# Turning the rows of the second norm of group 0 with VectorE blocks and a DRAM scratch instead of TensorE transposes

## The chip, the cores and the metric

The kernel runs on one core of a Trainium2 chip. The metric is the time of one execution on the device in microseconds (us). The program gives TensorE (PE), VectorE (DVE), ScalarE (ACT), GpSimd (POOL) and SyncE (SP) a written instruction stream each; the engines meet only through semaphores. SP and ACT also issue the DMAs.

## The reference

For each of 2 samples of 1024 tokens and 256 features (all float32):

```python
h = film(rmsnorm(x, norm1_w), cond, film1_w, film1_b)   # x*rsqrt(mean(x*x)+eps)*w, then *(1+scale)+shift
Q, K, V = h @ q_w + q_b, h @ k_w + k_b, h @ v_w + v_b
attn = softmax(Q @ K.T * D**-0.5)
x = x + (attn @ V) @ proj_w + proj_b
h = film(rmsnorm(x, norm2_w), cond, film2_w, film2_b)
out = x + gelu(h @ mlp_w1 + mlp_b1) @ mlp_w2 + mlp_b2    # hidden width 1024, exact gelu
```

`scale` and `shift` are one row per sample, made from `cond @ film_w + film_b`.

## The kernel before

The 2048 tokens are 16 tiles of 128; four tiles are a group. Every product is made of three passes with operands split into a high and a low part (`HI`, `LO`), so each normed operand is copied to its high part on POOL (`high_columns`) and its low part is subtracted on DVE (`low_columns`).

The stages are: the first norm and the projections of the four groups; attention over 16 steps, one tile of queries each; the MLP over the four groups. The first MLP products are mixed into the end of attention.

**One step t of attention.** PE makes `scores(t)` (12 products of 512 columns, line 785) and then `attention(t-4)` (24 products of 256 columns, line 859). On DVE the step is, in this order: `row_maximum(t)` (lines 652, 655), `crossed_lo(t-3)` (line 677), `add_attention(t-4)` (lines 683, 686), in steps 4 to 11 one film product (line 530, from the film weights of the second norm and the condition rows, both kept in SBUF) and after every fourth of them the coefficients (lines 539, 542), then `turn_blocks(t)`, a transpose of 32x32 blocks of the probabilities (line 672). ACT issues the store of the turned block to the DRAM tensor `crossing` (`store_turned(t-1)`, line 448), then makes `crossed_hi(t-3)` (line 436), then the exponentials `exp(t)` (line 425). SP reads the stored block back, in four DMAs that put the 32-row blocks across the partitions (`keys_first`, line 237). POOL, released by each `crossed_lo`, adds a bias to a residual row (line 341) and then, in its positions 0 to 3 and 6 to 9, splits a chunk of an MLP weight (lines 321 and 323). POOL's position p is released by `crossed_lo(p)`, that is in DVE's step p+3.

PE waits, before `attention(t-4)`, for `crossed_lo(t-4)` of DVE's step t-1; and before `scores(t)` for `exp(t-2)`.

**The second norm of group 0**, inside attention. ACT squares two rows in step 8 and two in step 9 (line 458), POOL makes the inverse root (lines 283, 286) in its position 6, DVE makes the normed rows in steps 11 and 12, two each (`normed_rows`, line 550), PE transposes them in step 13 (`transpose_rows(GROUPS, 4)`, 8 transposes of 128x128, line 777), ACT scales the columns out of PSUM at the end of step 14 (line 383), POOL copies the high part (line 291), and DVE's low part comes ahead of `row_maximum(15)` (d=0) and after `add_attention(11)` (d=1) in step 15 (line 573). The buffer `xn` holds the condition rows before it holds normed rows.

**The second norms of groups 1 to 3** already go another way: DVE turns `xn` in 32x32 blocks (`turn_rows`, line 559), SP stores the result to the DRAM tensor `rows_crossing` and reads it back in four DMAs, and ACT scales the columns out of SBUF (line 470).

Of the kernel before, what the change touches and what calls it, by code (L numbers as in the profile page):

```python
# [28 lines left out]
F32 = mybir.dt.float32  # L29
# [18 lines left out]
def film_block_kernel(nc, x, vectors, rows, qk_weights, vp_weights, k_w, film1_wT, film2_wT, out_bias,  # L48
# [7 lines left out]
    GT = 4  # L56
# [13 lines left out]
    with ctx:  # L70
# [42 lines left out]
        def weight(width):  # L113
# [6 lines left out]
        QK_END, VP_END = DT * (D + KW), at[0]  # L120
        film_wT = [weight(2 * D).rearrange("p t n -> p (t n)").rearrange("p (k d) -> p k d", d=D) for _ in range(2)]
        cond_rows = [keys_first[:, 0, :, :, :].rearrange("p a k n -> p (a k n)")[:, 0:B * D].rearrange(
            "p (r n) -> p r n", n=D), xn[:, 0:B, :]]
        turned = [turned_even[:, :], raw[:, VP_END:VP_END + N]]
        w1_raw, w2_raw = raw[:, 0:DT * H], raw[:, 0:HT * D]
        turned_rows = raw[:, 0:GT * D]
        columns_first = raw[:, GT * D:2 * GT * D].rearrange("p (a d j n) -> p a d j n", a=QT, d=DT, j=GT)
        flat_probs = probs[:, :, :].rearrange("p a n -> p (a n)")
        bv_wide = flat_probs[:, 0:DT * P].rearrange("p (t n) -> p t n", t=DT)
        wk = flat_probs[:, 256:256 + DT * D].rearrange("p (t n) -> p t n", t=DT)  # L130
# [61 lines left out]
        @block.sync  # L192
        def _(sp):
            def load(dst, src, done):
                sp.dma_start(dst, src).then_inc(done, 16)  # L195

            def load_x(g):
                b, t = divmod(g * GT, KT)
                load(x_rows[:, g * GT:(g + 1) * GT, :], x_v[:, b, t:t + GT, :], x_in[g])

            load(x_rows[:, 0:GT // 2, :], x_v[:, 0, 0:GT // 2, :], x_half_in)
            load(x_rows[:, GT // 2:GT, :], x_v[:, 0, GT // 2:GT, :], x_in[0])
            for e in range(DT):
                load(qk_raw[:, e, :], qk_weights[:, e, :], wqk_in[e])
            load(vcol[:, :], vectors, vec_in)
            load(cond_rows[0], rows[0:B, :].partition_broadcast(P), wide_in)
            load(film_wT[0], film1_wT, film_in[0])
            load(raw[:, QK_END:VP_END], vp_weights, wvp_in)
            load_x(1)
            load(wk, k_w, k_in)  # L210
            load(bias_rows[:, :, :], rows[B:B + 2, :].partition_broadcast(P), k_in)
            load(add_row[:, :, :], out_bias.partition_broadcast(P), rows_in)
            load_x(2)
            load_x(3)
            load(film_wT[1], film2_wT, film_in[1])

            sp.wait_ge(addrow_done, 1)
            load(w1_raw.rearrange("p (t n) -> p t n", t=DT), mlp_w1, w1_in)
            sp.wait_ge(coef_ready, B)
            sp.wait_ge(xT_done, GROUPS)  # L220
            load(cond_rows[1], rows[0:B, :].partition_broadcast(P), wide_in)

            for t in range(TILES):
                if 5 <= t < 9:
                    sp.wait_ge(mlp_ready, t - 4)
                    load(w2_raw[:, (t - 5) * 512:(t - 4) * 512].rearrange("p (t n) -> p t n", n=D),
                         mlp_w2[:, (t - 5) * 2:(t - 4) * 2, :], w2_in[t - 5])
                if t == 0:
                    sp.wait_ge(first_half_out, 16)
                else:  # L230
                    sp.wait_ge(turned_out[t % 2], 16 * (t // 2 + 1))
                if t >= 2:
                    sp.wait_ge(probsT_ready, t - 1)
                for q in range(QT):
                    if t == 0 and q == QT // 2:
                        sp.wait_ge(turned_out[0], 16)
                    sp.dma_start(
                        keys_first[q * Q:(q + 1) * Q, t % 2, :, :, :].rearrange("p a k n -> p a (k n)"),
                        crossing[t, :, q * KT * Q:(q + 1) * KT * Q].rearrange("(a p) n -> p a n", p=Q),
                    ).then_inc(keys_in[t % 2], 16)  # L240

            def cross_rows(g):
                sp.wait_ge(rows_turned, g)
                sp.dma_start(rows_crossing[g, :, :], turned_rows).then_inc(rows_out, 16)
                sp.wait_ge(rows_out, 16 * g)
                sp.wait_ge(h_done, DT * (GROUPS + g))
                for q in range(QT):
                    sp.dma_start(
                        columns_first[q * Q:(q + 1) * Q, :, :, :, :].rearrange("p a d j n -> p a (d j n)"),
                        rows_crossing[g, :, q * GT * DT * Q:(q + 1) * GT * DT * Q].rearrange("(a p) n -> p a n", p=Q),  # L250
                    ).then_inc(columns_in, 16)

            def store_rows(g):
                b, first = divmod(g * GT, KT)
                for j, end in ((0, 2), (2, 3), (3, 4)) if g == GROUPS - 1 else ((0, 2), (2, 4)):
                    sp.wait_ge(rows_done, TILES + g * GT + end)
                    sp.dma_start(out_v[:, b, first + j:first + end, :],
                                 x_rows[:, g * GT + j:g * GT + end, :]).then_inc(stored, 16)

            cross_rows(1)  # L260
            cross_rows(2)
            store_rows(0)
            cross_rows(3)
            for g in range(1, GROUPS):
                store_rows(g)
            sp.wait_ge(stored, 16 * (TILES // 2 + 1))

        @block.gpsimd
        def _(pool):
# [69 lines left out]
            for t in range(TILES):  # L339
                pool.wait_ge(probsT_ready, t + 1)  # L340
                pool.tensor_tensor(x_rows[:, t, :], x_rows[:, t, :], add_row[:, 0, :], ALU.add  # L341
                                   ).then_inc(residual_ready, 1)
                if t == 0:
                    pool.wait_ge(w1_in, 16)
                if t < 4:
                    split_w1(t)
                if 6 <= t < 10:
                    pool.wait_ge(w2_in[t - 6], 16)
                    split_w2(t - 6)
                if t == 6:  # L350
                    inverse_rms(GROUPS)
                if t == 11:
                    high_columns(GROUPS, 0)
                if 10 <= t < 10 + GT:
                    pool.wait_ge(xn_done, TILES + GT)
                    second_bias(t - 10)
                if t == 12:
                    inverse_rms(GROUPS + 1)
# [10 lines left out]
        def _(act):  # L369
# [80 lines left out]
            def squares_after(g, tiles=range(GT), place=lambda j: xn[:, j, :]):  # L450

                act.wait_ge(rows_done, g * GT + GT)
                if g <= 1:
                    act.wait_ge(xT_done, g + GROUPS)
                else:
                    act.wait_ge(rows_turned, g - 1)
                for j in tiles:
                    last = act.activation(place(j), x_rows[:, ds(g * GT + j, 1), :].rearrange("p t n -> p (t n)"),
                                          ACT.Square, accum_out=sumsq[:, ds(g * GT + (TILES + j), 1)])
# [2 lines left out]

            def columns_after(g):
                act.wait_ge(h_ready, g * DT + DT * GROUPS)
                if g == 0:
                    columns(GROUPS, 1, slice(0, 1), 4)
                else:
                    act.wait_ge(columns_in, 16 * QT * g)
                    for d in range(DT):
                        act.activation(h_full[:, d, :].rearrange("p (j a n) -> p j a n", j=GT, a=QT),  # L470
                                       columns_first[:, :, d, :, :].rearrange("p a j n -> p j a n"), ACT.Identity,
                                       bias=coef[:, 1, g // 2, DT + d:DT + d + 1],
                                       scale=coef[:, 1, g // 2, d:d + 1]).then_inc(h_done, 1)

            squares_place = [h_full[:, 0, D:2 * D], h_full[:, 1, 0:D], h_full[:, 1, D:2 * D], xn[:, GT - 1, :]]
            for t in range(TILES):
                if t > LAG:
                    store_turned(t - 1)
# [6 lines left out]
                exp(t)  # L485
                if t in (0, LAG - 1):
                    store_turned(t)
                if t in (8, 9):
                    squares_after(0, (2 * t - 16, 2 * t - 15), lambda j: squares_place[j])
                if t == TILES - 2:  # L490
                    columns_after(0)

# [33 lines left out]
        def _(dve):  # L526
# [26 lines left out]
            def turn_rows(g):  # L553

                dve.wait_ge(xn_done, TILES + GT * (g + 1))
                dve.wait_ge(mlp_ready, 8)
                if g > 1:
                    dve.wait_ge(rows_out, 16 * (g - 1))
                dve.transpose(turned_rows.rearrange("p (q d j n) -> p d j q n", q=QT, d=DT, j=GT),
                              xn[:, :, :].rearrange("p j (d q n) -> p d j q n", d=DT, q=QT)).then_inc(rows_turned, 1)  # L560

            def squares(g):
# [126 lines left out]
            for t in range(TILES):  # L689
# [19 lines left out]
                if LAG <= t < LAG + 2 * DT * B:  # L709
# [4 lines left out]
                    film_products(1, b, lambda n: h_full[:, 0, 0:D], (k,))  # L714
                    if k == 2 * DT - 1:
                        coefficients(1, b)
                if t in (TILES - 5, TILES - 4):
                    normed_rows(GROUPS, 0, range(2) if t == TILES - 5 else range(2, GT))
                if t == TILES - 1:
                    low_columns(GROUPS, slice(0, GW), (1,))  # L720
                if t >= LAG:
# [49 lines left out]
        def _(pe):  # L771
# [112 lines left out]
            for t in range(3, TILES):  # L884
                scores(t)
                if t >= LAG:
                    attention(t - LAG)
                if t == TILES - 3:
                    transpose_rows(GROUPS, 4)

            def hidden(g, m, before=True):
                n = g * HT + m
# [100 lines left out]
```

## Time and profile before

| | us |
|---|---|
| median of 3 runs | 229.39 (228.8 to 229.43) |
| the profiled execution | 229.35 |
| its span in the trace | 227.5 |
| what lies around the span | 1.85 |

| engine | busy us | share of the span |
|---|---|---|
| PE | 215.7 | 95% |
| DVE | 151.6 | 67% |
| ACT | 111.1 | 49% |
| POOL | 72.3 | 32% |

The trace is of one execution. The page of the profile gives busy times over the whole span; the chain of waits follows the work that ended last back from the end; the timeline lists one engine's instructions in order, with the idle time ahead of an instruction and what ended it in brackets.

### The profile page before, as it was taken

What the parts mean: (1) busy time and instruction counts of PE and PEld (TensorE: products, weight loads), DVE (VectorE), ACT (ScalarE), POOL (GpSimd) and SP (SyncE); (2) the same over time, 40 slices, a digit from 0 to 9 for tenths busy, and PEclk for the clock granted to TensorE, in tenths of its full rate; (3) what the DMA queues carried; (4) which work ended last, traced back from release to release, by engine and by line L of the source; (5) the groups of instructions that cost most, each with busy time, mean ns of one, the idle gap of its engine ahead of it and who ended that gap; (6) DMA issues with size and microseconds to landing.
All of it is one profiled execution on the core that took longest, in us unless ns stands there. A gap on an engine that the chain in (4) does not pass through costs nothing.

```text
span 227.5 us, 3463 instructions
## 1 busy us (share of the span) xinstructions
PE 215.7 (95%) x1260; PEld 188.1 (83%) x1260; DVE 151.6 (67%) x292; ACT 111.1 (49%) x207; POOL 72.3 (32%) x102
## 2 busy tenths in 40 slices
PE   0898999999999999999999999999999999999994
PEld 0677888897799999999999999888788878889993
DVE  0499875589799998899988973148624852445222
ACT  3157655334633355433368860494449444644440
POOL 1565763001366314752445316046004500200000
PEclk9999999999999999999999999999999999999999
DMA  5994001046866777763566462000610061002002
GB/s 166 339 411 194 3 0 46 0 156 198 274 207 215 250 231 251 232 201 119 173 221 209 133 192 79 3 0 0 225 54 0 6 218 53 3 0 92 0 3 92
DMA packets 18161, 29.86 MB, mean 131 GB/s; under 512 B 2144, under 2 KB 12128, under 8 KB 18016
## 3 DMA queue, kind: packets, MB, share of 16 engines
q1 hardware_dynamic: 15696, 21.25, 29.3%
q10 hardware_dynamic: 2448, 8.39, 9.8%
q8 instruction: 10, 0.16, 0.3%
q14 instruction: 7, 0.06, 0.1%
HBM read 17.58 MB, written 12.06 MB: 130 GB/s over the span
## 4 chain that ended last, share of the span: by engine, by line
PE 78%; DVE 12%; DMA 3%; ACT 2%; issue 2%; SPq 1%; ACTq 1%; DVEq 0%
PE psum L785 34%; PE psum L859 19%; PE psum L914 9%; PE psum L906 5%; PE psum L912 5%; DMA raw<-in_film_wT_dram 3%; PE psum L803 3%; ACT probs L425 2%; PE psum L797 2%; DVE row_max L652 2%; PE psum L777 1%; DVE x_rows L750 1%; SPq L195 1%; DVE raw L672 1%; DVE probsT L677 1%
## 5 line engine op out<-in xcount | busy, mean ns | idle before, releaser
L731 DVE TENSOR_TENSOR G_all<-probs,G_all 128x512 fp32r<-128x512 f32 x32 | 22.6, 717 | 44.4 <-ACT G_all L501 44.4
L859 PEld LDWEIGHTS psum<-V_all,probsT 128*128 128x128 f32 x384 | 47.4, 188 | 2.1 <-DVE probsT L677 0.8
L785 PE MATMUL psum<-hT,w 128*128 128x512 f32 x192 | 49.1, 392 | 0.0
L859 PE MATMUL psum<-V_all,probsT 128*128 128x256 f32 x384 | 48.0, 281 | 0.4 <-DVE probsT L677 0.4
L785 PE MATMUL psum<-hT,G_all 128*128 128x512 f32 x192 | 46.7, 393 | 0.0
L501 ACT ACTIVATE probs<-psum,vcol 128x512 f32<-128x512 f32 x32 | 22.0, 689 | 44.7 <-PE psum L785 44.3
L785 PEld LDWEIGHTS psum<-hT,G_all 128*128 128x128 f32 x192 | 35.0, 188 | 7.3 <-ACT probs L425 0.3
L785 PEld LDWEIGHTS psum<-hT,w 128*128 128x128 f32 x192 | 35.5, 188 | 6.8
L436 ACT CAST probsT<-keys_first 128x1024 fp32r<-128x1024 f32 x16 | 16.8, 1049 | 32.1 <-DVE raw L672 15.5
L341 POOL TENSOR_TENSOR x_rows<-x_rows,add_row 128x256 f32<-128x256 f32 x16 | 11.9, 742 | 63.8 <-DVE probsT L677 63.8
L914 PE MATMUL psum<-w,G_all 128*128 128x512 f32 x84 | 30.5, 398 | 0.0
L912 PE MATMUL psum<-w,G_all 128*128 128x256 f32 x96 | 26.7, 280 | 0.0
L291 POOL TENSOR_SCALAR hT<-h_full 128x512 fp32r<-128x512 f32 x16 | 11.3, 710 | 42.8 <-ACT h_full L470 33.8
L425 ACT ACTIVATE probs<-psum,exp_bias 128x1024 f32<-128x1024 f32 x16 | 17.9, 1121 | 9.6 <-DVE exp_bias L655 9.6
L501 ACT ACTIVATE G_all<-psum,vcol 128x512 fp32r<-128x512 f32 x32 | 21.8, 682 | 0.0
L652 DVE TENSOR_REDUCE row_max<-psum 128x1 f32<-128x1024 f32 x16 | 19.2, 1197 | 3.0 <-PE psum L785 3.0
L677 DVE TENSOR_TENSOR probsT<-keys_first,probsT 128x1024 fp32r<-128x1024 f32 x16 | 19.5, 1220 | 1.6 <-ACT probsT L436 0.9
L914 PEld LDWEIGHTS psum<-w,G_all 128*128 128x128 f32 x84 | 15.8, 188 | 3.7
L912 PEld LDWEIGHTS psum<-w,G_all 128*128 128x128 f32 x96 | 18.1, 189 | 0.9
L335 POOL TENSOR_TENSOR x_rows<-x_rows,add_row 128x256 f32<-128x256 f32 x16 | 13.8, 887 | 3.1 <-DVE xn L550 3.1
L573 DVE TENSOR_TENSOR hT<-h_full,hT 128x512 fp32r<-128x512 f32 x16 | 11.0, 714 | 3.0 <-POOL hT L291 3.0
L906 PEld LDWEIGHTS psum<-w,G_all 128*128 128x128 f32 x96 | 12.4, 191 | 0.5
(74 smaller groups left out, 256.7 us busy)
## 6 DMA issues: line engine op xcount, KB each, us to landing
keys_first<-crossing SPq DMA_DIRECT2D x64, 128.0 KB, 3.0
crossing<-raw ACTq DMA_DIRECT2D x8, 512.0 KB, 3.7
crossing<-turned ACTq DMA_DIRECT2D x7, 512.0 KB, 3.9
out_dram<-x_rows SPq DMA_DIRECT2D x7, 256.0 KB, 3.1
x_rows<-in_x_dram SPq DMA_DIRECT2D x3, 512.0 KB, 9.0
rows_crossing<-raw SPq DMA_DIRECT2D x3, 512.0 KB, 2.6
raw<-rows_crossing SPq DMA_DIRECT2D x12, 128.0 KB, 2.9
raw<-in_film_wT_dram SPq DMA_DIRECT2D x2, 512.0 KB, 8.6
```

Of the source, the lines that this page charges most:

```text
L335: pool.tensor_tensor(row, row, add_row[:, 1, :], ALU.add).then_inc(bias2_added, 1)
L425: act.activation(probs[:, parity, :], psum[:, 2 * parity:2 * parity + 2, :].rearrange("p a n -> p (a n)"), ACT.Exp, bias=exp_bias[:, t:t + ...
L436: act.copy(probsT[:, t % 2, HI, :, :].rearrange("p k (a n) -> p k a n", n=Q), keys_first[:, t % 2, :, :, :].rearrange("p a k n -> p k a n" ...
L501: act.activation(dst, bank(2 + m % 2), ACT.Gelu, bias=vcol[:, B1 + m:B1 + m + 1]).then_inc(gelu_done, 1)
L652: dve.reduce_max(row_max[:, col], psum[:, 2 * parity:2 * parity + 2, :].rearrange("p a n -> p (a n)"), AX_X, negate=True).then_inc(max_don ...
L677: dve.tensor_tensor(lo, keys_first[:, t % 2, :, :, :].rearrange("p a k n -> p k a n"), hi.bitcast(F32), ALU.subtract).then_inc(probsT_read ...
L731: dve.tensor_tensor(gelu[:, m, LO, :], gelu_full[:, m % 2, :], gelu[:, m, HI, :].bitcast(F32), ALU.subtract).then_inc(gelu_ready, 1)
L785: last = pe.matmul(dst, stationary(a, k), moving(b, k), start=(n == len(tiles) * len(PASSES) - 1), stop=(n == 0))
L859: last = pe.matmul(bank(6 + t % 2, D), probsT[:, t % 2, a, k, :], V_all[:, t // KT * KT + k, s, :], start=(n == 0), stop=(n == KT * len(PA ...
L906: last = pe.matmul(bank(4 + j, D), a, w2[:, m, b, :], start=(m == 0 and n == 0), stop=(m == HT - 1 and n == len(PASSES) - 1))
L912: last = pe.matmul(bank(4 + j, D), lo, w2[:, m, HI, :], start=False, stop=False)
L914: last = pe.matmul(bank(4 + j), hi, both, start=False, stop=(m == HT - 1))
```

## The change

The rows of the second norm of group 0 are turned as those of groups 1 to 3 are. Part by part:

- PE: the 8 transposes in step 13 are taken out.
- DVE: `normed_rows` moves from steps 11 and 12 to steps 9 and 10; `turn_rows(0)` is added in step 11, after the coefficients and ahead of `turn_blocks(11)`. It writes where the film weights of the second norm lay.
- ACT: all four squares are made in step 8; after `exp(11)` ACT waits for the turn and issues the store of 512 KB to `rows_crossing`; the columns in step 14 are read from SBUF instead of PSUM.
- SP: ahead of the reads of tile 12, four reads of 128 KB each bring the rows back, into the place of two tiles of the projected queries that are no longer used.
- POOL: the inverse root moves from position 6 (after a weight split) to position 5 (which has none).
- The condition rows are loaded into `h_full` instead of `xn`, after the last low part of the projections instead of after the last transposes.

```diff
         cond_rows = [...,
-            "p (r n) -> p r n", n=D), xn[:, 0:B, :]]
+            "p (r n) -> p r n", n=D), h_full[:, 1, :].rearrange("p (r n) -> p r n", n=D)]
+        turned_rows_0 = film_wT[1].rearrange("p k d -> p (k d)")
+        columns_first_0 = G_all[:, 6:8, :, :, :]...
 # SP
-            sp.wait_ge(xT_done, GROUPS)
+            sp.wait_ge(h_ready, DT * GROUPS)
             load(cond_rows[1], rows[0:B, :].partition_broadcast(P), wide_in)
+            def read_rows(g, place):
+                sp.wait_ge(rows_out, 16 * (g + 1))
+                for q in range(QT):
+                    sp.dma_start(place[q * Q:(q + 1) * Q, ...], rows_crossing[g, :, ...]).then_inc(columns_in, 16)
             for t in range(TILES):
...
+                if t == 12:
+                    read_rows(0, columns_first_0)
 # POOL
-                if t == 6:
+                if t == 5:
                     inverse_rms(GROUPS)
 # ACT
-                if t in (8, 9):
-                    squares_after(0, (2 * t - 16, 2 * t - 15), lambda j: squares_place[j])
+                if t == 8:
+                    squares_after(0, range(GT))
+                if t == 11:
+                    act.wait_ge(rows_turned, 1)
+                    act.dma_start(rows_crossing[0, :, :], turned_rows_0).then_inc(rows_out, 16)
                 if t == TILES - 2:
                     columns_after(0)          # waits for columns_in, reads columns_first_0
 # DVE
-                if t in (TILES - 5, TILES - 4):
-                    normed_rows(GROUPS, 0, range(2) if t == TILES - 5 else range(2, GT))
+                if t in (9, 10):
+                    normed_rows(GROUPS, 0, range(2) if t == 9 else range(2, GT))
+                if t == 11:
+                    turn_rows(0)
 # PE
-                if t == TILES - 3:
-                    transpose_rows(GROUPS, 4)
```

The counts of the semaphores of groups 1 to 3 shift by one with it; their order stays.

## Rows read from the trace of the kernel before

**Rows 1.** The page's busy times over the whole span.

```profile
PE 215.7 (95%) x1260; PEld 188.1 (83%) x1260; DVE 151.6 (67%) x292; ACT 111.1 (49%) x207; POOL 72.3 (32%) x102
```

**Rows 2.** Chain of waits, steps 12 to 16: start, us, what.

```profile
101.99 2.84 PE psum L859 x24
...
107.61 2.84 PE psum L859 x24
110.45 0.87 PE psum L777 x8
...
119.71 5.87 PE psum L859 x48
```

**Rows 3.** Timeline of DVE: two of step 9's instructions, first of step 11.

```profile
85.23 1.18 DVE L652 TENSOR_REDUCE row_max<-psum 128x1 f32<-128x1024 f32 x1
...
89.10 1.23 DVE L672 STREAM_TRANSPOSE raw<-probs 128x1024 f32<-128x1024 f32 x1
...
96.42 1.23 DVE L652 TENSOR_REDUCE row_max<-psum 128x1 f32<-128x1024 f32 x1 [0.59 <-PE psum L785]
```

**Rows 4.** Timeline of DVE, from step 11's coefficients to step 13.

```profile
100.32 0.44 DVE L539 TENSOR_TENSOR coef<-film_sum,vcol 128x4 f32<-128x4 f32 x1
...
100.87 1.66 DVE L550 TENSOR_SCALAR xn<-x_rows,rstd 128x256 f32<-128x256 f32 x2
102.45 1.23 DVE L672 STREAM_TRANSPOSE raw<-probs 128x1024 f32<-128x1024 f32 x1
103.61 1.18 DVE L652 TENSOR_REDUCE row_max<-psum 128x1 f32<-128x1024 f32 x1
...
105.23 1.23 DVE L677 TENSOR_TENSOR probsT<-keys_first,probsT 128x1024 fp32r<-128x1024 f32 x1
...
109.13 1.18 DVE L652 TENSOR_REDUCE row_max<-psum 128x1 f32<-128x1024 f32 x1
...
112.46 1.24 DVE L672 STREAM_TRANSPOSE raw<-probs 128x1024 f32<-128x1024 f32 x1
```

**Rows 5.** Timeline of all engines: a `crossed_lo`, and PE's wait for it.

```profile
61.16 1.23 DVE L677 TENSOR_TENSOR probsT<-keys_first,probsT 128x1024 fp32r<-128x1024 f32 x1
...
62.44 2.75 PE L859 MATMUL psum<-V_all,probsT 128*128 128x256 f32 x21 [0.43 <-DVE probsT L677]
```

**Rows 6.** Timeline of POOL: weight splits in positions 6, 8 and 9.

```profile
88.86 0.80 POOL L321 TENSOR_SCALAR w<-raw 128x512 fp32r<-128x512 f32 x1
89.74 1.29 POOL L323 TENSOR_TENSOR w<-raw,w 128x512 fp32r<-128x512 f32 x1
...
100.84 1.29 POOL L323 TENSOR_TENSOR w<-raw,w 128x512 fp32r<-128x512 f32 x1
...
107.24 0.66 POOL L321 TENSOR_SCALAR w<-raw 128x512 fp32r<-128x512 f32 x1
```

**Rows 7.** Line 550 in steps 11, 12, and the MLP: ns min/median/max, first, last start.

```profile
L550 DVE TENSOR_SCALAR xn<-x_rows,rstd x2: 342/870/1399, 100.9 to 102.2; 128x256 f32<-128x256 f32 x2
...
L550 DVE TENSOR_SCALAR xn<-x_rows,rstd x2: 461/584/707, 107.0 to 107.3; 128x256 f32<-128x256 f32 x2
...
L550 DVE TENSOR_SCALAR xn<-x_rows,rstd x4: 348/348/349, 154.1 to 154.9; 128x256 f32<-128x256 f32 x4
```

**Rows 8.** Groups by line: the turn of rows, groups 1 to 3; busy, mean ns.

```profile
L559 DVE STREAM_TRANSPOSE raw<-xn 128x1024 f32<-128x1024 f32 x3 | 3.7, 1233 | 0.0
```

**Rows 9.** Timeline of DVE, the first score reduction of step 15.

```profile
119.74 1.23 DVE L652 TENSOR_REDUCE row_max<-psum 128x1 f32<-128x1024 f32 x1 [0.26 <-PE psum L785]
```

**Rows 10.** DMA issues over the span: KB each, median us to landing.

```profile
crossing<-raw ACTq DMA_DIRECT2D x8, 512.0 KB, 3.7
...
rows_crossing<-raw SPq DMA_DIRECT2D x3, 512.0 KB, 2.6
```

**Rows 11.** Line 237, the four reads of tile 12: issue ns, starts, and landing.

```profile
L237 SPq DMA_DIRECT2D keys_first<-crossing x4: 303/432/433, 113.0 to 114.3; - x4
...
DMA to landing us min/median/max: 2.6/3.4/4.1
```

More of the change, by code:

```diff
@@ L127, in film_block_kernel @@
         columns_first = raw[:, GT * D:2 * GT * D].rearrange("p (a d j n) -> p a d j n", a=QT, d=DT, j=GT)
+        turned_rows_0 = film_wT[1].rearrange("p k d -> p (k d)")
+        columns_first_0 = G_all[:, 6:8, :, :, :].rearrange("p t s d n -> p (t s d n)").bitcast(F32).rearrange(
+            "p (a d j n) -> p a d j n", a=QT, d=DT, j=GT)
         flat_probs = probs[:, :, :].rearrange("p a n -> p (a n)")
@@ L219, in _ @@
             sp.wait_ge(coef_ready, B)
-            sp.wait_ge(xT_done, GROUPS)
+            sp.wait_ge(h_ready, DT * GROUPS)
             load(cond_rows[1], rows[0:B, :].partition_broadcast(P), wide_in)
+            def read_rows(g, place):
+                sp.wait_ge(rows_out, 16 * (g + 1))
+                for q in range(QT):
+                    sp.dma_start(
+                        place[q * Q:(q + 1) * Q, :, :, :, :].rearrange("p a d j n -> p a (d j n)"),
+                        rows_crossing[g, :, q * GT * DT * Q:(q + 1) * GT * DT * Q].rearrange("(a p) n -> p a n", p=Q),
+                    ).then_inc(columns_in, 16)
             for t in range(TILES):
@@ L242, in cross_rows @@
             def cross_rows(g):
-                sp.wait_ge(rows_turned, g)
+                sp.wait_ge(rows_turned, g + 1)
                 sp.dma_start(rows_crossing[g, :, :], turned_rows).then_inc(rows_out, 16)
-                sp.wait_ge(rows_out, 16 * g)
                 sp.wait_ge(h_done, DT * (GROUPS + g))
[L247 to L251, printed above, removed]
+                read_rows(g, columns_first)
             def store_rows(g):
@@ L452, in squares_after @@
                 act.wait_ge(rows_done, g * GT + GT)
-                if g <= 1:
-                    act.wait_ge(xT_done, g + GROUPS)
+                if g == 0:
+                    act.wait_ge(xT_done, GROUPS)
                 else:
-                    act.wait_ge(rows_turned, g - 1)
+                    act.wait_ge(rows_turned, g)
                 for j in tiles:
@@ L464, in columns_after @@
                 act.wait_ge(h_ready, g * DT + DT * GROUPS)
[L465 to L475, printed above, removed]
+                act.wait_ge(columns_in, 16 * QT * (g + 1))
+                place = columns_first if g else columns_first_0
+                for d in range(DT):
+                    act.activation(h_full[:, d, :].rearrange("p (j a n) -> p j a n", j=GT, a=QT),
+                                   place[:, :, d, :, :].rearrange("p a j n -> p j a n"), ACT.Identity,
+                                   bias=coef[:, 1, g // 2, DT + d:DT + d + 1],
+                                   scale=coef[:, 1, g // 2, d:d + 1]).then_inc(h_done, 1)
             for t in range(TILES):
@@ L555, in turn_rows @@
                 dve.wait_ge(xn_done, TILES + GT * (g + 1))
-                dve.wait_ge(mlp_ready, 8)
+                if g > 0:
+                    dve.wait_ge(mlp_ready, 8)
                 if g > 1:
-                    dve.wait_ge(rows_out, 16 * (g - 1))
-                dve.transpose(turned_rows.rearrange("p (q d j n) -> p d j q n", q=QT, d=DT, j=GT),
+                    dve.wait_ge(rows_out, 16 * g)
+                dve.transpose((turned_rows if g else turned_rows_0).rearrange("p (q d j n) -> p d j q n", q=QT, d=DT, j=GT),
                               xn[:, :, :].rearrange("p j (d q n) -> p d j q n", d=DT, q=QT)).then_inc(rows_turned, 1)
```

## Prediction

> **What bounds the kernel now.** I read the busy times first: PE is busy 95% of the span, DVE 67% [rows 1]. That average hides the stage in question, so I read the chain of waits there next. From step 4 on PE follows itself: scores, attention, scores, with no other engine between, and the 8 transposes of step 13 stand in that chain as a piece of 0.87 us [rows 2]. Taking them out is worth 0.87 us if PE then waits for nothing new. So the third view is the timeline of DVE in the same steps, to see how late DVE may become. In steps 10 and 11 it still waited for PE (0.59 us ahead of step 11) [rows 3]; in step 12, behind two normed rows, it began its reduction at 103.61 [rows 4], 1.62 after the scores were there at 101.99 [rows 2]. The reader should see two engines that both have nearly no idle time here: PE's period is 2.84 + 2.78 = 5.62 us a step (2.78 is 107.61 - 101.99 - 2.84 [rows 2]), DVE's is 3.87 + 1.16 = 5.03 in a step with a film product (85.23 to 89.10 is everything ahead of the turn of blocks [rows 3]; 102.45 to 103.61 is the turn [rows 4]), and 109.13 to 112.46 plus 1.16 = 4.49 in one without [rows 4].
>
> **When PE stalls.** attention(t-4) wants `crossed_lo(t-4)`, which DVE makes in step t-1. It begins 1.62 after a late step's start (103.61 to 105.23 [rows 4]) and lasts 1.23, and PE goes on 0.05 after its end (61.16 + 1.23 against 62.44 [rows 5]): ready 2.90 after DVE's step begins. PE wants it one scores after the scores that the step reduces, 5.62 later if PE runs through. So DVE may be 2.72 us late at the start of a step before PE waits; in step 12 before, it was 1.62 late.
>
> **What the change does, part by part.**
>
> *PE.* 0.87 us less.
>
> *DVE, the turn of rows.* One more block transpose in step 11. The same instruction took 1.233 us for the other groups [rows 8]; on a busy DVE the next one starts 1.16 after it, as after a turn of blocks [rows 4]: +1.16.
>
> *DVE, the normed rows.* The same four instructions, two steps earlier, and here lies the choice. Alone one takes 0.348 us (the MLP [rows 7]). In step 11 one took 1.399: it began at 100.87, 0.03 after POOL's second split instruction (100.84, 1.29 long [rows 6]), and so ended 0.14 after that had ended. In step 12 the second of the pair began at 107.3 and took 0.707, to 108.0 [rows 7], again just after the POOL instruction beside it (107.24 + 0.66 = 107.90 [rows 6]). So a normed row comes out only once the POOL instruction in progress is over. In step 9 POOL is in position 6, with a weight split: line 321 from 88.86 to 89.66 and line 323 from 89.74 to 91.03 [rows 6]. The normed rows would start at 89.10, where the turn of blocks stands now [rows 3]: the first is held to about 89.8, by then line 323 has begun, and the second is held to 91.17, so the pair costs 2.0 us. Both engines are released by the same `crossed_lo`, so step 10, with position 7's split, repeats this: 4.0 us in all, where steps 11 and 12 paid 1.58 + 1.0 = 2.58 (100.87 to 102.45 [rows 4]; 107.0 to 108.0 [rows 7]). The bounds are 0.70 a pair (two times 0.348, nothing held) and 2.0; taking the price of the one pair seen beside line 323 as it stands gives 1.58 a pair. I take 2.0, because both long rows are explained by the end of the POOL instruction and not by a share of the port.
>
> The Trainium skill, "SBUF — State Buffer", section "SBUF: two separate sides", says that the port pair that VectorE and GpSimd share is an exclusive lock held for a whole instruction, and that the loser blocks fully. By that rule the pair in each of steps 9 and 10 waits for two whole instructions and the sum below comes out as I give it; by the pair's price of step 11 it would be 0.84 lower. The trace agrees with the rule in the two held rows, 1.399 and 0.707 us.
>
> *ACT and POOL.* Four squares in step 8 instead of two add some 1.0 us of ACT time there, behind which the store of turned block 8 is queued; that block is not turned before 85.2 (where DVE goes on to step 9 [rows 3]), and ACT would wait for it, so this wait covers the squares. The root in position 5 has no split beside it and the normed rows want it only at 89.1: nothing, and position 6 gets shorter; without that cover DVE would wait for it by as much as it is late. ACT's wait for the turn in step 11 stands ahead of the store of turned block 11, which DVE makes later still: nothing. Its issue is 0.4 us of ACT's slack, and the columns cost the same from SBUF within 0.1.
>
> *The condition rows.* Loaded after the last low part of the projections, but wanted only by the film product of step 4, behind the `crossed_lo` of 61.16 [rows 5], long after the projections: nothing.
>
> *The sum.* DVE's step 10 begins at 85.23 + 3.87 + 2.0 + 1.16 = 92.26, step 11 at 99.29. There `crossed_lo(8)` is ready at 102.19 and PE wants it at 101.99: 0.20 lost. Step 11 has film, coefficients (0.55, 100.32 to 100.87 [rows 4]) and two turns: step 12 begins at 99.29 + 3.87 + 0.55 + 2.32 = 106.03, 2.42 later than before. `crossed_lo(9)` is ready at 108.93; PE, with attention(8) from 102.19, has its scores at 107.81: 1.12 lost. Lost 1.32, saved 0.87: PE's step 14 begins 0.45 later than before. After that DVE makes up (4.49 against 5.62): steps 13 and 14 begin at 110.52 and 115.01, 0.46 behind the scores of step 14. Step 15 has the low part (some 0.6 us) ahead of its reduction, which would start near 120.15; PE's scores are there at 119.71 + 0.45 = 120.16 [rows 2], so nothing more is lost, but nothing is left over either: before, DVE had 0.26 there [rows 9]. Behind it PE sets the pace to the end, and the 0.45 goes through whole: 229.35 + 0.45 = 229.8 us for the profiled execution, whose time is within 0.04 of the median 229.39.
>
> **Rivals.**
>
> *The normed rows are not held twice.* With a pair at 1.29 (half the 2.58 of before) step 12 begins at 104.61, `crossed_lo(9)` is ready at 107.51, PE wants it at 107.61: no stall, and 229.35 - 0.87 = 228.5. Anything cheaper gives the same, since PE is then the limit. For it: line 321 was slower than its 0.66 in some positions, so its end may fall otherwise. Against: the start of the pair falls inside line 321 by 0.24 us.
>
> *A pair costs 1.58.* Step 12 begins at 105.19, the stall is 0.48, and the time 229.35 - 0.39 = 229.0.
>
> *The added transfers make the keys of tile 11 late.* The rows' store of 512 KB goes out near 104.9, just ahead of the store of turned block 11 on the same queue at 106.1. With the medians (2.6 for the rows, 3.7 for the block [rows 10]) block 11 lands at 109.8, and its last read, 1.3 after the first and 4.1 long [rows 11], lands at 115.2. ACT wants it at 115.4, ahead of `exp(14)` and `crossed_lo(11)`. It decides from 0.2 us of delay on, and if the store waits for half of the rows' 2.6, all of step 14 is 1.1 late, step 15 has no slack, and PE loses 1.0 more: 230.8. For it: the reads of tile 12 spread from 2.6 to 4.1 beside one store. Against: the rows' store has mostly landed when block 11's begins. The Trainium skill, "Trainium Kernel Development and Optimization", section "Key Constraints", says that DMAs of all issuing queues run on the same 16 engines and interleave, which is this case; no row before shows two such stores back to back.
>
> *Line 542 loses its place.* In step 11 line 539 ended at 100.76 [rows 4] and line 542 slipped in ahead of line 323 of 100.84 [rows 6]; if line 323 comes first, the coefficients cost 1.3 more, step 12 starts that much later and the time is 231.1.
>
> **How the numbers follow.** Forecast 0.45 (its own range 229.5 to 230.2); a pair at 1.58, 0.15; not held twice, 0.17; late keys, 0.18 (230.3 to 230.9); line 542, 0.05. The change can't fail to take effect: the transposes are gone. A difference under 0.3%, 0.69 us, can't be told from none here: the bounds are 228.70 and 230.08. Faster: 0.17. Slower: late keys, line 542 and the part of the forecast above 230.08 (0.08), together 0.31. Same: the rest, 0.52. The range, 228.4 to 230.9, holds all but the last rival and the tails.
>
> **What would show it.** No line 777 at 110; in steps 9 and 10 one line 550 of 1.3 us or more each and DVE's step 12 near 106.0; PE waiting on line 677 ahead of attention(8) and attention(9), 0.2 and 1.1 us; no DMA wait at line 436 of tile 11. I am wrong if DVE's step 12 begins before 105 (then faster), or if line 436 in step 14 waits for `keys_first` (then slower).

## The result

The changed kernel takes 230.34 us (median of 20 runs, 229.51 to 232.0) against 229.38 us (20 runs, 228.8 to 230.99): a ratio of 1.0046, 95% interval 1.0033 to 1.0059. It is slower by more than the 0.3% that can be told from none. The forecast was 229.8 us, within 0.3%; its range held the time, but its likeliest outcome, no difference that can be told from none, did not come. The profiled execution took 229.90 us, 0.55 more than the profiled one before, with a span of 228.1 us. So the trace shows little more than half of what the medians lose, and the two parts have to be explained apart.

The transposes of [rows 2] are gone: no group of line 777's kind stands in step 13. The timeline of DVE in the changed kernel answers to [rows 3] and [rows 4] (line 558 is `normed_rows`, 568 the turn of rows, 661 `row_maximum`, 686 `crossed_lo`, 582 the low part):

```profile
85.03 1.22 DVE L661 TENSOR_REDUCE row_max<-psum 128x1 f32<-128x1024 f32 x1
...
88.84 2.07 DVE L558 TENSOR_SCALAR xn<-x_rows,rstd 128x256 f32<-128x256 f32 x2
90.83 1.23 DVE L681 STREAM_TRANSPOSE raw<-probs 128x1024 f32<-128x1024 f32 x1
91.99 1.18 DVE L661 TENSOR_REDUCE row_max<-psum 128x1 f32<-128x1024 f32 x1
...
95.85 2.07 DVE L558 TENSOR_SCALAR xn<-x_rows,rstd 128x256 f32<-128x256 f32 x2
97.84 1.23 DVE L681 STREAM_TRANSPOSE turned<-probs 128x1024 f32<-128x1024 f32 x1
99.00 1.18 DVE L661 TENSOR_REDUCE row_max<-psum 128x1 f32<-128x1024 f32 x1
...
103.54 1.24 DVE L568 STREAM_TRANSPOSE raw<-xn 128x1024 f32<-128x1024 f32 x1
104.70 1.20 DVE L681 STREAM_TRANSPOSE raw<-probs 128x1024 f32<-128x1024 f32 x1
105.83 1.18 DVE L661 TENSOR_REDUCE row_max<-psum 128x1 f32<-128x1024 f32 x1
...
116.61 1.22 DVE L686 TENSOR_TENSOR probsT<-keys_first,probsT 128x1024 fp32r<-128x1024 f32 x1 [0.27 <-ACT probsT L444]
...
119.50 0.86 DVE L582 TENSOR_TENSOR hT<-h_full,hT 128x512 fp32r<-128x512 f32 x1
120.29 1.21 DVE L661 TENSOR_REDUCE row_max<-psum 128x1 f32<-128x1024 f32 x1
```

Each normed pair takes 2.07 us (the next instruction starts 1.99 after the pair's start), and steps 9, 10 and 11 follow each other with no idle time. The timeline of POOL in the same steps (answering to [rows 6]; lines 329 and 331 are the weight split) shows beside what they stand:

```profile
88.59 0.79 POOL L329 TENSOR_SCALAR w<-raw 128x512 fp32r<-128x512 f32 x1
89.47 1.29 POOL L331 TENSOR_TENSOR w<-raw,w 128x512 fp32r<-128x512 f32 x1
...
95.61 0.80 POOL L329 TENSOR_SCALAR w<-raw 128x512 fp32r<-128x512 f32 x1
96.49 1.29 POOL L331 TENSOR_TENSOR w<-raw,w 128x512 fp32r<-128x512 f32 x1
```

The split ends at 90.76 and 97.78, the pairs at 90.91 and 97.92: 0.15 and 0.14 behind it. What it costs is in the timeline of PE (line 870 is `attention`, 90.44 the start of attention(6), 120.05 that of attention(11)):

```profile
90.44 3.00 PE L870 MATMUL psum<-V_all,probsT 128*128 128x256 f32 x24
...
96.05 3.00 PE L870 MATMUL psum<-V_all,probsT 128*128 128x256 f32 x24
...
101.89 3.11 PE L870 MATMUL psum<-V_all,probsT 128*128 128x256 f32 x24
...
108.72 3.10 PE L870 MATMUL psum<-V_all,probsT 128*128 128x256 f32 x24 [0.98 <-DVE probsT L686]
...
114.43 3.00 PE L870 MATMUL psum<-V_all,probsT 128*128 128x256 f32 x24
...
120.05 6.06 PE L870 MATMUL psum<-V_all,probsT 128*128 128x256 f32 x48
```

PE's period of 5.61 becomes 5.84 ahead of 101.89 (from 96.05) and 6.83 ahead of 108.72. It was waiting for `crossed_lo(8)` and `crossed_lo(9)`.

### The profile page after: what moved, and what is told of

Its sections match the earlier page's. It is cut to its first block, busy times and chain, and to the rows that moved or that the text cites. A ratio compares the mean times of both kernels' runs of the same rounds, so it can differ in the third digit from the quotient of the medians.

```text
span 228.1 us, 3452 instructions
## 1 busy us (share of the span) xinstructions
PE 215.3 (94%) x1252; PEld 187.0 (82%) x1252; DVE 153.9 (67%) x293; ACT 110.9 (49%) x207; POOL 71.9 (32%) x102
## 4 chain that ended last, share of the span: by engine, by line
PE 69%; DVE 18%; ACT 4%; issue 3%; DMA 3%; ACTq 1%; SPq 1%; DVEq 0%
PE psum L796 29%; PE psum L870 15%; PE psum L923 9%; PE psum L915 5%; PE psum L921 5%; DMA raw<-in_film_wT_dram 3%; PE psum L814 3%; DVE raw L681 2%; DVE xn L558 2%; ACT probsT L444 2%; ACT probs L433 2%; DVE probsT L686 2%; PE psum L808 2%; DVE row_max L661 2%; DVE x_rows L761 1%
```

## The experiments

Theory A: the weight splits on POOL hold the normed pairs, DVE becomes late, and PE waits for it. Rival B: the added transfers (1 MB around steps 11 to 13) make the keys late. A third, C: the added block transpose alone is too much for DVE. Every run was timed beside the kernel before, whose medians were 229.31 to 229.41 us there and whose single runs went from 228.65 to 231.15; each kernel is the changed one with the edit shown, unless another is named. A median is of 12 runs, but of 7 in e1 and e6 and of 11 in e8; the lowest and the highest run stand in brackets.

| run | median us | ratio to the kernel before, 95% interval |
|---|---|---|
| e0_after_again | 230.23 (229.84 to 231.54) | 1.0038 (1.0021 to 1.0055) |
| e1_normed_first | 228.42 (227.97 to 228.77) | 0.9949 (0.9931 to 0.9968) |
| e2_splits_moved | 228.90 (227.85 to 229.87) | 0.9979 (0.9960 to 0.9998) |
| e4_quarter_read | 230.31 (229.54 to 231.71) | 1.0037 (1.0017 to 1.0058) |
| e5_move_alone | 229.78 (229.44 to 230.63) | 1.0021 (1.0007 to 1.0036) |
| e6_splits_moved_quarter_transfers | 228.23 (227.90 to 228.59) | 0.9950 (0.9931 to 0.9968) |
| e7_quarter_transfers | 229.89 (229.58 to 230.82) | 1.0027 (1.0010 to 1.0044) |
| e8_one_pair_first | 228.49 (228.06 to 229.14) | 0.9958 (0.9943 to 0.9973) |
| e9_splits_moved_again | 228.96 (228.46 to 229.78) | 0.9991 (0.9975 to 1.0007) |
| e10_quarter_store | 229.66 (228.42 to 230.17) | 1.0008 (0.9989 to 1.0027) |
| e11_quarter_read_splits_moved | 228.53 (227.91 to 229.75) | 0.9969 (0.9948 to 0.9990) |
| e12_normed_first_two_turns | 228.73 (227.94 to 230.27) | 0.9982 (0.9961 to 1.0002) |

**The changed kernel again.** No edit.

> The changed kernel once more, on the chip of the next three. Theory A (the normed rows are held by the weight splits of GpSimd, DVE runs late, TensorE waits for it): 229.8 to 230.4 us, a wait of about 1.0 us ahead of attention(9) and two normed pairs of 2.0 us in the profile again. Rival B (the added transfers make the keys of later tiles late): the same time, but the waits for keys_first at line 444 differ from execution to execution and go with the time.

As expected: pairs of 2.07 us and a wait of 0.96 us ahead of attention(9). ACT was idle for 2.31 us ahead of `crossed_hi(11)`, and the profile puts that down to the keys of tile 11. But 2.30 us is what ACT waits there for DVE's turned block in the move alone, which has no added transfers: the keys cost 0.01 us here, and 0.16 of the 2.46 us in the first profile.

**The normed pairs ahead of `crossed_lo`.**

```diff
+                if t in (9, 10):
+                    normed_rows(GROUPS, 0, range(2) if t == 9 else range(2, GT))
                 if t >= LAG:
                     crossed_lo(t - LAG + 1)
...
-                if t in (9, 10):
-                    normed_rows(GROUPS, 0, range(2) if t == 9 else range(2, GT))
```

> The normed pairs of steps 9 and 10 stand ahead of crossed_lo, so before GpSimd is released to its weight split. A: a pair costs 0.7 us instead of 2.0, step 12 of DVE begins near 103.3 instead of 105.8, no wait of TensorE for crossed_lo in steps 11 to 13, and the 0.87 us of the transposes are gained: 228.5 us. B: all transfers are as in the changed kernel, so the keys stay late: 229.3 us or more. A third, C (the block transpose alone is too much for DVE in step 11): the wait ahead of attention(9) stays at some 0.5 us or more, about 229.0 to 229.5.

228.42 us. The same four instructions, moved ahead of `crossed_lo` within their step, take 0.61 and 0.60 us a pair. From the timeline of DVE in this run:

```profile
86.17 0.61 DVE L558 TENSOR_SCALAR xn<-x_rows,rstd 128x256 f32<-128x256 f32 x2
...
91.78 0.60 DVE L558 TENSOR_SCALAR xn<-x_rows,rstd 128x256 f32<-128x256 f32 x2
...
102.68 1.18 DVE L661 TENSOR_REDUCE row_max<-psum 128x1 f32<-128x1024 f32 x1
```

And the chain of waits is PE alone through attention, with no piece of transposes and no wait:

```profile
101.52 2.84 PE psum L870 x24
104.36 2.78 PE psum L796 x12
107.13 2.84 PE psum L870 x24
...
118.36 5.87 PE psum L870 x48
```

The block transpose and all transfers are still in this kernel, so C falls, and B as the cause of the whole loss. ACT was still idle for 3.17 us ahead of `crossed_hi(11)`, 0.87 of them for late keys, but here nobody waited for it.

**The splits moved instead of the pairs.**

```diff
-                if 6 <= t < 10:
-                    pool.wait_ge(w2_in[t - 6], 16)
-                    split_w2(t - 6)
                 if t == 5:
                     inverse_rms(GROUPS)
+                if t in (4, 5, 8, 9):
+                    chunk = t - 4 if t < 6 else t - 6
+                    pool.wait_ge(w2_in[chunk], 16)
+                    split_w2(chunk)
```

> DVE is as in the changed kernel; GpSimd splits weight chunks 0 and 1 in its positions 4 and 5 instead of 6 and 7, so that nothing long runs beside the normed pairs. A: a pair costs 0.7 to 0.9 us, no wait ahead of attention(9), 228.5 us. B: 229.3 us or more. C: 229.0 to 229.5.

DVE's program is untouched, and each pair takes 0.61 us: what held them was POOL's split, not their place on DVE. PE no longer waits ahead of attention(9). But the time is 228.90, not 228.5. In its profile DVE begins step 12 at 104.32, 2.47 behind the start of attention(8) (101.85); with the pairs moved it was 1.32 (102.68 against 101.36). Most of the difference is the split again: at its new place it holds another instruction, `crossed_lo(6)` in step 9, which takes 2.14 us instead of 1.23 (line 687 of this kernel) and ends 1.08 behind POOL's line 331 (86.85 and 1.30 long):

```profile
87.09 2.14 DVE L687 TENSOR_TENSOR probsT<-keys_first,probsT 128x1024 fp32r<-128x1024 f32 x1
```

So DVE stays late here, and PE waits 0.18 us for `crossed_lo(12)` ahead of attention(12), at the end of a chain through DMAs.

**A quarter of the reads.**

```diff
-                        place[q * Q:(q + 1) * Q, :, :, :, :]...
-                        rows_crossing[g, ...].rearrange("(a p) n -> p a n", p=Q),
+                        place[q * Q:(q + 1) * Q, 0:QT if g else 1, :, :, :]...
+                        rows_crossing[g, ...].rearrange("(a p) n -> p a n", p=Q)[:, 0:QT if g else 1, :],
```

> The changed kernel with only a quarter of each of the four reads of the rows of group 0 (the other three quarters of the columns are left as they lay, so the output of group 0's MLP is of other data). A: the wait of about 1.0 us ahead of attention(9) stays, 229.8 us; what the changed kernel loses beyond that goes. B: 228.5 to 229.0 us, no wait for keys_first at line 444 in steps 14 and 15.

230.31 us, and the wait ahead of attention(9) is 0.97: A's part stands. A had also expected what is lost beyond the profile to go with it, and it didn't. With the smaller reads the keys came in time: ACT's idle time ahead of `crossed_hi(11)` and `crossed_hi(12)` is 2.34 and 0.96 us, where it was 2.46 and 1.49 in the first profile and is 2.30 and 1.01 in the move alone. The time stayed all the same, against B.

**The move alone.** The kernel before with the pairs, the squares, the root and the condition rows moved as in the change; no turn, no added transfers, TensorE transposes kept. Of the edit the pairs are shown; the other moves are those of the change.

```diff
-                if t in (TILES - 5, TILES - 4):
-                    normed_rows(GROUPS, 0, range(2) if t == TILES - 5 else range(2, GT))
+                if t in (9, 10):
+                    normed_rows(GROUPS, 0, range(2) if t == 9 else range(2, GT))
```

> The kernel before with only the move: squares in step 8, the root in GpSimd's position 5, the normed pairs in steps 9 and 10 behind crossed_lo, the condition rows in h_full; no block transpose, no added transfers, TensorE transposes kept. A (pairs held by the weight splits): pairs of 2.0 us, step 12 of DVE near 104.7, TensorE waits 0.2 to 0.3 us ahead of attention(8) and hardly ahead of attention(9), the 0.87 us stays in: 229.5 to 229.7 us. B (transfers): no change, 229.35.

229.78 us, a little over the expected 229.7, with pairs of 2.07 us and step 12 at 104.83; attention(8) comes 0.26 us beyond PE's period. The move alone makes the kernel slower, by a ratio of 1.0021 (1.0007 to 1.0036): it has the cost without the gain.

**Splits moved and a quarter of all added transfers.**

```diff
-                    act.dma_start(rows_crossing[0, :, :], turned_rows_0).then_inc(rows_out, 16)
+                    act.dma_start(rows_crossing[0, :, 0:D], turned_rows_0[:, 0:D]).then_inc(rows_out, 16)
```

(and the reads as in the quarter above, all four from those columns)

> As the run with the splits moved, with a quarter of the bytes of the rows' store and reads (the rest of group 0's columns left as it lay). A with DVE late as the only cause: 228.9 us again, the same spread of its runs. B, now narrowed (where DVE is late, the added transfers make the keys of tiles 11 and 12 late and account for the rest): 228.4 to 228.6 us and runs within 0.8 us of each other.

228.23 us, 7 runs within 0.69 us of each other: 0.67 less than with whole transfers, and no wait of PE at attention(12) in the profile. B narrowed had expected this, but it isn't shown by it: of the 0.61 us between the two profiles (228.65 and 228.04) 0.44 lies ahead of attention(6), long before the added transfers. PE's timeline with whole transfers and, below it, with a quarter:

```profile
90.62 3.00 PE L871 MATMUL psum<-V_all,probsT 128*128 128x256 f32 x24
```

```profile
90.18 3.00 PE L872 MATMUL psum<-V_all,probsT 128*128 128x256 f32 x24
```

With whole transfers PE had waited 0.44 us for ACT near 53 us, ahead of scores(4). Eight of the 14 profiles have such a wait, of 0.18 to 0.56 us; no run tests what decides it.

**The changed kernel with a quarter of the added transfers.** The same edit, on the changed kernel.

> The changed kernel with a quarter of the bytes of the rows' store and reads (the rest of group 0's columns left as it lay). A: 230.2 to 230.3 us, as the changed kernel. B narrowed: 229.8 us, and fewer runs above 230.5.

229.89 us; two of 12 runs above 230.5, where the changed kernel had eight of 20 the first time and two of 12 the second. The median points B's way, but its interval (1.0010 to 1.0044) overlaps the changed kernel's. PE waits 0.98 us ahead of attention(9) as before, so this loss has nothing to do with the added transfers. Ahead of attention(8) it waits 0.44 us, more than before: attention(8) comes 0.59 beyond the period (96.03 to 102.23), where it was 0.23. The reason is a late landing in step 9, of the keys of tile 6 for `crossed_hi(6)` (line 445), some 19 us before the rows are stored:

```profile
85.83 1.05 ACT L445 CAST probsT<-keys_first 128x1024 fp32r<-128x1024 f32 x1 [1.60 <-DMA keys_first<-crossing]
```

`crossed_lo(6)` waited 0.38 us for this, and with DVE busy from there to step 12 PE paid for it. So a late DVE also passes on delays of transfers that every version has.

**One pair ahead, one behind.**

```diff
-                if t in (9, 10):
-                    normed_rows(GROUPS, 0, range(2) if t == 9 else range(2, GT))
+                if t == 10:
+                    normed_rows(GROUPS, 0, range(2, GT))
...
+                if t == 9:
+                    normed_rows(GROUPS, 0, range(2))
                 if t >= LAG:
                     crossed_lo(t - LAG + 1)
```

> The changed kernel with the pair of step 9 ahead of crossed_lo and the pair of step 10 left behind it. A: one pair of 0.6 and one of 2.0 us, step 12 of DVE near 104.4, which is 2.6 us behind its scores and just under the 2.72 that TensorE bears: no wait ahead of attention(9) above 0.1 us, profile near 228.5, median between the run with both pairs ahead (228.4) and that with the splits moved (228.9). If the limit of 2.72 is wrong and the loss goes in proportion to DVE's time: half way between 228.4 and 230.2, 229.3 us.

228.49 us, and the limit is met to a hundredth. Timelines of DVE and, below it, of PE:

```profile
94.12 2.08 DVE L558 TENSOR_SCALAR xn<-x_rows,rstd 128x256 f32<-128x256 f32 x2
97.28 1.18 DVE L661 TENSOR_REDUCE row_max<-psum 128x1 f32<-128x1024 f32 x1
104.10 1.18 DVE L661 TENSOR_REDUCE row_max<-psum 128x1 f32<-128x1024 f32 x1
```

```profile
101.37 3.00 PE L872 MATMUL psum<-V_all,probsT 128*128 128x256 f32 x24
106.99 3.10 PE L872 MATMUL psum<-V_all,probsT 128*128 128x256 f32 x24
```

DVE begins step 12 at 104.10, 2.73 behind the start of attention(8) at 101.37, and PE goes from there to attention(9) in 5.62 us, its undisturbed period. The period after that is 5.71 (to 112.70). So one held pair costs 0.1 us in the profile and nothing that the medians can tell (228.49 against 228.42); the second one costs the rest. All transfers are whole here and DVE is later than with the splits moved, but PE has no wait at attention(12), and the time is not the 228.9 us of that run: this speaks against B narrowed.

**The splits moved, again, with store and reads cut apart.** First the measure, then a quarter of the store with whole reads, then the whole store with a quarter of the reads; the edits are those above.

> The run with the splits moved, again, as the measure of the next two: 228.9 us, between 228.6 and 229.1.

> The splits moved, the store of the rows cut to a quarter of its bytes, the reads whole (they read that quarter four times, so group 0's columns are other data). If the store, which goes out on the queue just ahead of the block of tile 11, is what delays that block: 228.2 to 228.4 us. If the reads are what delays the keys: 228.9 us. If neither does: 228.9 us in this and the next.

> The splits moved, the store whole, a quarter of the bytes of the reads (the rest of group 0's columns left as it lay). Store: 228.9 us. Reads: 228.2 to 228.4 us.

228.96, 229.66 and 228.53 us. A smaller store doesn't help (it was slower, and its reads all went to the same quarter of the scratch, so it is no clean test); smaller reads help by 0.43 us here, where they had not helped the changed kernel. The spread of the runs (1.3 us and more) leaves these medians uncertain by some tenths. The profiled executions tell more (229.45, 229.12 and 229.75 us; the first and the third lie above the medians of their kernels). Chain of waits of the splits moved again, then PE's timeline:

```profile
104.43 3.89 DMA crossing<-raw
...
113.13 4.53 DMA G_all<-rows_crossing
```

```profile
122.61 3.11 PE L871 MATMUL psum<-V_all,probsT 128*128 128x256 f32 x24 [0.89 <-DVE probsT L687]
```

The same for the quarter store:

```profile
109.07 4.97 DMA crossing<-turned
...
116.01 3.91 DMA keys_first<-crossing
```

```profile
122.31 3.11 PE L872 MATMUL psum<-V_all,probsT 128*128 128x256 f32 x24 [0.42 <-DVE probsT L688]
```

And for the quarter of the reads:

```profile
105.04 3.71 DMA crossing<-raw
...
111.58 3.84 DMA keys_first<-crossing
```

```profile
122.90 3.11 PE L872 MATMUL psum<-V_all,probsT 128*128 128x256 f32 x24 [0.61 <-DVE probsT L688]
```

Three executions, each with a different transfer late on the chain (the rows of group 0, the block of tile 12, the keys of tile 11), and each time the loss comes out at one place: PE waits 0.4 to 0.9 us ahead of attention(12), at the end of step 15. Where the store of the rows is whole, the chain shown begins with the block of tile 11, 3.89 and 3.71 us long. Over all 14 profiles this block landed 2.6 us after its issue where no store or a quarter of one went out ahead of it on ACT's queue (five profiles), and after 2.8 to 3.9 us behind a whole one (nine): the whole store does delay the block, by 0.2 to 1.3 us.

**Both pairs ahead, the turn made twice.** `normed_first` with the block transpose of the rows issued a second time.

> Both normed pairs ahead of crossed_lo, all transfers whole, and the block transpose of the rows made twice, so DVE's step 12 begins 1.2 us later, near 103.9 and some 2.3 us behind its scores, under the 2.72 that TensorE bears. A alone (only a wait of TensorE for DVE costs time): 228.4 us, as with one turn. B narrowed (DVE late, though within that limit, plus whole transfers): 228.8 to 229.0 us.

DVE began step 12 at 103.89, as worked out, and the profiled execution (227.94 us) had no wait of PE. The median was 228.73, with runs up to 230.27, where one turn had 228.42 and, in 7 runs, none over 228.77. That lies between the two expectations; the intervals overlap. The spread decides nothing either, since the kernel before went from 228.65 to 231.15 us beside it.

## Why the prediction came out as it did

*The transposes.* The 0.87 us is there to be had: with the pairs out of the way the kernel gains 0.91 us (228.42 against 229.33 of the kernel before beside it).

*The limit of 2.72 us.* Right, counted from the start of attention in PE's timeline. With DVE late by 2.73 PE didn't wait; in the changed kernel it was late by 3.94 (105.83 against 101.89), and attention(9) came 1.22 beyond the period, the overrun.

*The normed rows.* Right, the term that decides: 2.0 us a pair predicted, 1.99 or 2.00 to the next start measured, twice in each of the five profiles of kernels that kept both pairs there (two of the changed one, its two quarter versions, the move alone), and 0.6 wherever no split ran beside them. The Trainium skill's lock ("SBUF — State Buffer", "SBUF: two separate sides") agrees, and the pair's own price of step 11, 1.58, which would have put the time at 229.0, doesn't.

*Step 11.* The turn of rows cost 1.16 (103.54 to 104.70), as taken. Line 550 of the changed kernel, the second coefficient instruction, kept its place ahead of the split: that rival did not occur in the profiles.

*The two waits.* 0.20 and 1.12 predicted. By PE's periods they are 0.23 and 1.22, and the period after the second is 0.10 longer, 5.71 (108.72 to 114.43). Together 1.55 instead of 1.32. Against the transposes that makes the way from attention(6) to attention(11) 29.61 us (90.44 to 120.05), where it was 28.94 (90.61 to 119.55): 0.67 later and not 0.45. This is the one mis-sized term of the sum, by 0.2 us, and two things make it up. The prediction took PE's wish for `crossed_lo(8)` from the chain of waits, 101.99 [rows 2], where PE's own timeline of the kernel before has attention(8) start 0.16 earlier; and 0.10 is the slower period behind the wait.

```profile
90.61 3.00 PE L859 MATMUL psum<-V_all,probsT 128*128 128x256 f32 x24
...
101.83 3.00 PE L859 MATMUL psum<-V_all,probsT 128*128 128x256 f32 x24
...
119.55 6.03 PE L859 MATMUL psum<-V_all,probsT 128*128 128x256 f32 x48
```

This stretch of PE is where the runs show A best, since no added transfer held it up in any profile: 29.61 to 29.65 us in three profiles with both pairs behind `crossed_lo` and the turn (29.97 in the fourth, with its late keys of tile 6), 29.39 in the move alone with its transposes, and 28.02 to 28.16 in all eight profiles with at most one pair held, whatever their transfers. That the forecast of 229.8 met the profiled 229.90 so closely is in part luck: attention(6) began 0.17 us earlier than before, for which no run gives the reason, and that hid most of the 0.2.

*"Nothing more is lost, but nothing is left over either."* True of both profiles of the changed kernel, but its typical run takes 0.44 us more than the profiled one (230.34 against 229.90), and the sum has no term for that. In the profile `crossed_hi(11)` waited for its keys until 115.53, where 115.4 had been given as the point from which it decides; `crossed_lo(11)` came 0.27 late and PE still lost nothing at attention(12). The reads of that tile, from the view of line 250 (answering to [rows 11]):

```profile
L250 SPq DMA_DIRECT2D keys_first<-crossing x4: 303/360/426, 108.8 to 110.3; - x4
...
DMA to landing us min/median/max: 2.8/3.0/5.2
```

The worst of the four took 5.2 us where 4.1 had been assumed. The block of tile 11, on the same queue as the rows' store, landed 2.8 us after its issue, 0.2 later than in the kernel before (its reads were issued at 108.76). So in this execution a slow read did more than the store that the rival named; with the splits moved the block itself was up to 1.3 us late. I gave the rival 0.18, and the median lies in its range of 230.3 to 230.9, but its mechanism isn't shown for the changed kernel: with a quarter of the reads the keys came in time, and the time was 230.31 all the same.

What the runs show is a loss that varies. With no slack in steps 14 and 15 a landing some tenths late can be lost by PE at attention(12): seen in four profiles of kernels with the splits moved, 0.2 to 0.9 us, and in neither profile of the changed kernel. A late landing in step 9 is lost as well where DVE has no idle time after it, seen in one profile. And attention(6) itself began between 90.06 and 91.23 us over all 14 profiles, for reasons ahead of everything that was moved in attention. Which of these makes the typical run of the changed kernel longer than its profiles, which are among its shortest runs (229.90 and 229.84), stays open. The medians don't settle it: a quarter of both transfers took off 0.67 us with the splits moved and some 0.3 to 0.4 us in the changed kernel (229.89 against 230.23 and 230.34), the reads alone 0.43 and nothing, the store alone nothing.

So of the 0.96 us between the medians 0.55 stands in the profiles, and that is A (0.67 in the stretch above, less most of the earlier start); for the other 0.4 the late transfers behind a late DVE are one candidate, not shown.

The version to keep is the change with its normed pairs ahead of `crossed_lo`: 228.42 us, 0.9949 (0.9931 to 0.9968) of the kernel before, with 7 runs within 0.80 us of each other, where the 20 runs of the changed kernel lie within 2.49.

## What to carry to other kernels

When work is moved off the engine that bounds a stage, add up the idle time of the engine that takes it, step by step, and ask how late that engine may become before the first one waits; up to that limit the load was nearly free here (0.1 us), and beyond it the loss was the whole overrun. Before moving a VectorE instruction, look at what GpSimd does at the new place: the duration of a short one can be that of its neighbour, and a place earlier in the step, before the neighbour is released, can be worth more than the whole change. Moving the neighbour instead can make it hold something else. A schedule filled to the last tenth can also pass a late transfer on to the time. So compare medians, and in traces the way between two fixed points rather than the whole: here the start of the stage alone differed by more than the change costs.

## What the hardware showed that was not expected

Two normed rows take 0.60 to 0.61 us or 2.06 to 2.08 us, with no value between in steps 9 and 10 of any profile: a pair that a split holds ends 0.14 to 0.15 us behind it. Reads of 128 KB issued within 1.5 us of each other landed after 2.8 to 5.2 us. PE's 24 products of an attention took 3.10 or 3.11 us instead of 3.00 where `crossed_lo` let them go, after a wait, and also where it came just in time (106.99 with one pair ahead): running at the limit costs 0.1 us. The second 256 KB store of tile 0, near 46 us, took 1.26 to 1.63 us to issue on ACT in the eight profiles where PE then waited ahead of scores(4), and 0.99 to 1.14 in the six where it didn't.
